# 23 chunks of v and five pairs of their convolution made in the third stage, and the gating of out_s moved to VectorE

### What does this kernel compute?

```python
qkv = conv1x1(W_qkv, x)
q_s, k_s, v_s = jnp.split(qkv, 3, axis=1)
v_s_conv = lax.conv_general_dilated(v_s, W_dw, window_strides=(1, 1), padding='SAME', feature_group_count=c, ...)
attn = jax.nn.softmax(jnp.einsum('bhcn,bhdn->bhcd', q, k) * scale_s, axis=-1)
out_s = jnp.einsum('bhcd,bhdn->bhcn', attn, v).reshape(b, c, h, w)
out_s = conv1x1(W_proj_s, out_s + v_s_conv)
xf = jnp.fft.rfft2(x, norm='ortho')
spatial_weights = conv1x1(W_ff2, jax.nn.gelu(conv1x1(W_ff1, x), approximate=False))
freq_weights = jnp.fft.rfft2(spatial_weights, norm='ortho')
out_f = jnp.fft.irfft2(xf * freq_weights, s=(h, w), norm='ortho')
out_f = conv1x1(W_proj_f, out_f)
gate_f = jax.nn.sigmoid(conv1x1(W_gsf, out_s) + b_gsf[:, None, None])
gate_s = jax.nn.sigmoid(conv1x1(W_gfs, out_f) + b_gfs[:, None, None])
return x + out_s * gate_s + out_f * gate_f
```

### What was edited?

The first 23 chunks of v are made and copied inside the third stage's loop (one in each iteration from the ninth on), and the first five pairs of the convolution take their seed and their 35 VectorE taps there too, two taps an iteration from iteration 14. The other 77 taps are spread over 28 iterations of the last stage. In the last stage every engine's list is put in a new order with smaller lags. VectorE multiplies `out_s`, read from PSUM, by `gate_s`, which GpSimd did from the copy in SBUF; GpSimd keeps its two additions. `out_s` takes two PSUM banks in turn, each free when VectorE has gated it. The softmax steps come earlier. Ten small loads are issued on GpSimd's queue, after the fourth patch load, with a semaphore of their own; their waits go with them.

```diff
@@ -281,9 +281,9 @@
         def x1_again(t): return 4 + t % 2
         def y_in(t): return 6 + t % 2
         def outf_high(t): return 8 + t % 2
-        def outf_low(t): return 2 + t % 2
-        def conv_v(t): return (10, 11, 12, 13, 32, 33)[t % 6]
-        def convs_v(n): return conv_v(2 * n)
+        def outf_low(t): return 10 + t % 2
+        def convs_v(n): return (0, 2, 30, 32, 34)[n % 5]
+        def conv_v(t): return convs_v(t // 2) + t % 2
...
@@ -312,8 +312,14 @@

         def turned_bank(t): return 2 if t < STEPS - 1 else 7

-        no_v = STEPS - 7
-        def v_bank(t): return (0, 7)[t % 2]
+        early_v, early_pairs, v_lag = 23, 5, 9
+        def s_bank(t): return (5, 0)[t % 2]
+
+        frame = plane_a[:, :, :].rearrange("p a b -> p (a b)")[:, PAD - 1:PAD - 1 + H * PAD].rearrange("p (r n) -> p r n", n=PAD)
+
+        def frame_for(n):
+
+            return 2 * n + 3 if 2 * n + 2 < early_v else early_v + 1
...
-            skewed([(0, load_x1), (8, reload_x1), (12, store_y)])
+            skewed([(0, load_x1), (25, reload_x1), (28, store_y)])
...
             def make_v(t):

+                if t == 0:
+                    pe.wait_ge(small_dve, 7)
                 moved(pe, x1_loaded, t)
-                done(pe, v_saved, t, 2)
-                mm(bank[:, v_bank(t), :], weight("v1"), flat(x1_in(t)), start=True, stop=True).then_inc(v_made, 1)
+                done(pe, v_saved, t, 1)
+                mm(bank[:, 7, :], weight("v1"), flat(x1_in(t)), start=True, stop=True).then_inc(v_made, 1)
...
+            skewed([(0, columns), (0, score), (1, rows), (1, at_end(make_mix)), (3, rows_back), (v_lag, before(early_v, make_v))])
...
             def project_s(t):

+                if t == 0:
+                    pe.wait_ge(small_dve, 12)
                 pair_done(pe, conv1, t)
-                done(pe, out_s_done, t, 1)
-                mm(four(bank[:, 5, :]), mix[:, :], rows_of(inner_a, t), start=True, stop=False)
-                mm(bank[:, 5, :], weight("proj_s"), flat(conv_v(t)), start=False, stop=True).then_inc(out_s_made, 1)
+                done(pe, weighted_s, t, 2)
+                mm(four(bank[:, s_bank(t), :]), mix[:, :], rows_of(inner_a, t), start=True, stop=False)
+                mm(bank[:, s_bank(t), :], weight("proj_s"), flat(conv_v(t)), start=False, stop=True).then_inc(out_s_made, 1)

...
-            skewed([(0, after(4, make_v)), (6, columns_back), (7, before(no_v, make_gate_f)), (7, project_f),
-                    (7, after(no_v, make_gate_f)), (6, project_s)])
+            def make_late_v(t):
+
+                if t + early_v < STEPS:
+                    make_v(t + early_v)
+
+            skewed([(0, make_late_v), (0, project_s), (0, columns_back), (0, make_gate_f), (1, project_f)])

...
             def save_v(t):

                 done(act, v_made, t)
-                op(rows_of(inner_a, t), four(bank[:, v_bank(t), :]), ACT.Copy).then_inc(v_saved, 1)
-
-            def make_last_taps_v(t):
-
-
-                if t % 2:
-                    return
-                n, j = t // 2, ACT_TAPS[1][0]
-                if t == 0:
-                    act.wait_ge(frame_cleared, 1)
-                done(act, v_saved, min(t + 2, STEPS - 1))
-                done(act, out_s_made, t + 1, 6)
+                op(rows_of(inner_a, t), four(bank[:, 7, :]), ACT.Copy).then_inc(v_saved, 1)
+
+            def make_seed_v(n):
+
+                j = ACT_TAPS[1][0]
+                act.wait_ge(frame_cleared, frame_for(n))
+                done(act, v_saved, min(2 * n + 2, STEPS - 1))
+                if n >= early_pairs:
+                    done(act, out_s_made, 2 * (n - early_pairs) + 1)
                 op(eight(convs_v(n)), tap_rows(n, j), ACT.Copy, scale=taps1[:, j:j + 1]).then_inc(seeded_v, 1)

-            skewed([(0, exponents), (0, split),
-                    (1, at_end(lambda: save_v(0), lambda: save_v(1))), (1, copy_spec),
-                    (2, at_end(lambda: save_v(2), lambda: make_last_taps_v(0))),
-                    (3, at_end(lambda: save_v(3))), (3, copy_back)])
+            def make_early_seed(t):
+
+                if t % 2 == 0 and t // 2 < early_pairs:
+                    make_seed_v(t // 2)
+
+            def make_late_seed(t):
+
+                if t % 2 == 0 and t // 2 + early_pairs < PAIRS:
+                    make_seed_v(t // 2 + early_pairs)
+
+            skewed([(0, exponents), (0, split), (1, copy_spec), (v_lag + 1, before(early_v, save_v)), (3, copy_back),
+                    (v_lag + 4, make_early_seed)])
...
             def finish_gate_s(t):

                 done(act, outf_made, t)
-                done(act, base_done, t, 2)
+                done(act, weighted_s, t, 2)
                 op(flat(gate_s(t)), bank[:, 4, :], ACT.Sigmoid, bias=vector("b_gfs")).then_inc(gate_s_done, 1)
...
             def copy_out_s(t):

                 done(act, out_s_made, t)
                 done(act, gate_f_made, t, 2)
-                done(act, base_done, t, 2)
-                op(flat(out_s(t)), bank[:, 5, :], ACT.Copy).then_inc(out_s_done, 1)
+                op(flat(out_s(t)), bank[:, s_bank(t), :], ACT.Copy).then_inc(out_s_done, 1)

...
-            skewed([(1, after(4, save_v)), (6, gather_y), (7, copy_outf), (8, before(no_v, finish_gate_f)),
-                    (3, after(2, make_last_taps_v)), (8, finish_gate_s), (8, after(no_v, finish_gate_f)), (7, copy_out_s)])
+            def gather_next_y(t):
+
+                if t + 1 < STEPS:
+                    gather_y(t + 1)
+
+            def save_late_v(t):
+
+                if t + early_v < STEPS:
+                    save_v(t + early_v)
+
+            all_done(act, back_done)
+            gather_y(0)
+            skewed([(0, copy_out_s), (0, gather_next_y), (0, copy_outf), (0, save_late_v), (0, finish_gate_f), (1, finish_gate_s),
+                    (2, make_late_seed)])
...
+            def clear_frame(t):
+
+                if t == 0:
+                    v.memset(plane_a[:, 0, 0:W + 1], 0.0)
+                if t < early_v:
+                    v.memset(frame[:, t * ROWS:(t + 1) * ROWS, 0:2], 0.0).then_inc(frame_cleared, 1)
+
+            def clear_rest():
+
+                v.memset(frame[:, early_v * ROWS:, 0:2], 0.0).then_inc(frame_cleared, 1)
+
+            def add_tap_v(n, m):
+
+                own = DVE_TAPS[1]
+                if m == 0:
+                    dve.wait_ge(frame_cleared, frame_for(n))
+                    dve.wait_ge(seeded_v, n + 1)
+                else:
+                    dve.wait_ge(dve_chain, chain_before(1, n) + m)
+                v.scalar_tensor_tensor(out=eight(convs_v(n)), in0=tap_rows(n, own[m]), scalar=taps1[:, own[m]:own[m] + 1],
+                                       in1=eight(convs_v(n)), op0=ALU.mult, op1=ALU.add
+                                       ).then_inc(dve_chain if m < len(own) - 1 else conv1, 1)
+
+            first_tap = v_lag + 5
+
+            def early_tap(t, k):
+
+                g = 2 * (t - first_tap) + k
+                if 0 <= g < early_pairs * len(DVE_TAPS[1]):
+                    add_tap_v(g // len(DVE_TAPS[1]), g % len(DVE_TAPS[1]))
+
+            def early_tap_one(t):
+                early_tap(t, 0)
+
+            def early_tap_two(t):
+                early_tap(t, 1)
+
+            skewed([(1, split_up_s), (0, early_tap_one), (2, multiply), (0, early_tap_two), (0, softmax), (v_lag, clear_frame),
+                    (1, at_end(clear_rest))])
...
+            late_taps = (PAIRS - early_pairs) * len(DVE_TAPS[1])
+            late_steps = STEPS - 4
+
+            def late_tap(t, k):
+
+                done_before, own = (late_taps * u // late_steps for u in (t, t + 1))
+                for g in range(done_before, own)[k]:
+                    add_tap_v(early_pairs + g // len(DVE_TAPS[1]), g % len(DVE_TAPS[1]))
+
+            def taps_ahead(t):
+                late_tap(t, slice(0, 1))
+
+            def taps_on(t):
+                late_tap(t, slice(1, 2))
+
+            def taps_end(t):
+                late_tap(t, slice(2, None))
+
+            def gate_out_s(t):
+
+                done(dve, gate_s_done, t)
+                done(dve, out_s_done, t)
+                done(dve, y_done, t, 2)
+                v.tensor_tensor(flat(base(t)), bank[:, s_bank(t), :], flat(gate_s(t)), ALU.mult).then_inc(weighted_s, 1)
...
-            skewed([(4, conv_of_v), (6, cut_outf), (4, conv_of_v_on), (8, before_last(gate_out_f)), (4, conv_of_v_end)])
+            skewed([(2, before(late_steps, taps_ahead)), (0, cut_outf), (2, before(late_steps, taps_on)), (1, before_last(gate_out_f)),
+                    (1, before_last(gate_out_s)), (2, before(late_steps, taps_end))])
...
+            def load_rest(t):
+
+                if t != 3:
+                    return
+                for name in VECTORS:
+                    if name != "conv_b":
+                        load_vector(name, small_in)
+                g.dma_start(head_of[:, :], head_of_d).then_inc(small_in, 16)
```

(74 more changed lines are left out.)

3 lines of the change are left out of this document (removed).

### What did one profiled run look like?

The page is one execution under the profiler, slowest core; times in us unless marked ns, Lnnn a source line. Parts: engine busy times, 40 slices in busy tenths (PEclk is TensorE's granted clock), DMA queues, the critical chain, the costliest instruction groups (busy, mean ns, idle before and its releaser), DMA issues.

```text
span 812.0 us, 15868 instructions; the slowest of 8 cores (805.0 to 812.0 us)
## 1 busy us (share of the span) xinstructions
PE 720.9 (89%) x4447; PEld 584.1 (72%) x4447; DVE 628.2 (77%) x893; ACT 449.0 (55%) x1032; POOL 370.1 (46%) x320
## 2 busy tenths in 40 slices
PE   2689999999789999997899999999888888888775
PEld 2678888898579998986799999997444444444443
DVE  5868999995268777874555566555999999999995
ACT  2446666676346666664455555555655455546443
POOL 1000100110025545553255455554287877879786
PEclk9898999999889999999899999999999999999999
DMA  8992333332445555540100000001232332332123
GB/s 187 220 251 79 95 92 103 105 93 70 138 119 175 175 176 176 157 144 27 53 1 2 1 1 1 2 1 56 88 104 79 118 116 79 119 115 91 53 78 105
DMA packets 57012, 78.06 MB, mean 96 GB/s; under 512 B 5848, under 2 KB 24032, under 8 KB 56928
## 3 DMA queue, kind: packets, MB, share of 16 engines
q1 hardware_dynamic: 52256, 68.65, 27.9%
q0 software_dynamic: 4672, 8.39, 4.2%
HBM read 51.86 MB, written 25.17 MB: 95 GB/s over the span
## 4 chain that ended last, share of the span: by engine, by line
PE 66%; DVE 19%; issue 12%; ACT 1%; DMA 1%; DVEq 0%; POOL 0%; ACTq 0%; SPq 0%; POOLq 0%
DVE ring L1117 14%; PE bank L779 7%; PE bank L635 4%; PE bank L693 4%; PE bank L657 3%; PE bank L637 3%; PE bank L670 3%; PE bank L768 3%; PE bank L760 3%; PE bank L746 3%; PE bank L664 3%; PE bank L789 3%; PE bank L788 3%; PE bank L593 3%; PE bank L595 2%
## 5 line engine op out<-in xcount | busy, mean ns | idle before, releaser
L1117 DVE SCALAR_TENSOR_TENSOR ring<-plane_a,taps,ring 128x1024 f32<-128x1024 f32 x112 | 198.9, 1786 | 6.2 <-ACT ring L1015 2.3
L1130 DVE SCALAR_TENSOR_TENSOR ring<-plane_a,taps,ring 128x1024 f32<-128x1024 f32 x105 | 132.8, 1278 | 5.8 <-PE bank L637 3.4
L1414 POOL TENSOR_TENSOR ring_r<-ring,ring_r 128x512 fp32r<-128x512 f32 x31 | 39.9, 1288 | 115.7 <-ACT ring_r L942 115.7
L1406 POOL DMA_DIRECT2D ring_r<-in_patches x32 | 16.9, 534 | 162.1 <-PE bank L637 162.1
L1456 POOL TENSOR_TENSOR ring<-ring 128x512 f32<-128x512 f32 x31 | 58.5, 1886 | 35.7 <-ACT ring L1040 31.8
L1465 POOL TENSOR_TENSOR ring<-ring 128x512 f32<-128x512 f32 x31 | 66.7, 2155 | 16.5 <-DVE ring L1369 16.5
L593 PE MATMUL bank<-ring_r,weights_high 128*128 128x512 f32 x128 | 62.5, 489 | 10.8 <-DVE ring L1369 9.4
L1333 DVE TENSOR_TENSOR ring<-ring,bank 128x260 f32<-128x260 f32 x128 | 45.8, 421 | 33.2 <-ACT ring L993 33.2
L1444 POOL TENSOR_TENSOR ring<-ring 128x260 f32<-128x260 f32 x32 | 23.6, 737 | 95.5 <-DVE ring L1333 95.5
L779 PE MATMUL bank<-ring,squares 128*128 128x260 f32 x256 | 62.9, 389 | 1.4 <-DVE ring L1333 1.4
L1459 POOL TENSOR_TENSOR ring<-ring 128x512 f32<-128x512 f32 x31 | 60.8, 1963 | 6.6 <-POOL ring L1456 6.6
(11 more groups left out here) (172 smaller groups left out, 1948.1 us busy)
## 6 DMA issues: line engine op xcount, KB each, us to landing
ring<-x_scratch SPq DMA_DIRECT2D x64, 256.0 KB, 2.9
ring_r<-in_patches POOLq DMA_DIRECT2D x32, 256.0 KB, 3.0
q_scratch<-ring SPq DMA_DIRECT2D x32, 256.0 KB, 2.0
ring<-q_scratch SPq DMA_DIRECT2D x32, 256.0 KB, 3.1
ring<-in_x SPq DMA_DIRECT2D x32, 256.0 KB, 3.8
x_scratch<-ring SPq DMA_DIRECT2D x32, 256.0 KB, 2.5
out<-ring SPq DMA_DIRECT2D x32, 256.0 KB, 3.0
plane_a<-in_x SPq DMA_DIRECT2D x14, 512.0 KB, 10.2
```

The lines of the kernel that those rows point to most:

```text
L1117: ins = v.scalar_tensor_tensor(out=eight(slots), in0=tap_rows(t // 2, own[m]), scalar=taps[:, own[m]:own[m] + 1], in1=eight(slots if m els ...
L1130: v.scalar_tensor_tensor(out=eight(parts(n)), in0=tap_rows(n, own[m]), scalar=taps0[:, own[m]:own[m] + 1], in1=eight(parts(n) if m else se ...
```

### How long did it take before?

| | before |
|---|---|
| median of the runs | 814.67 us (814.22 to 815.21) |
| the profiled execution, its span | 813.53 us, 812.0 us |
| PE (TensorE matmul) busy | 720.9 us, 89% |
| DVE (VectorE) busy | 628.2 us, 77% |
| ACT (ScalarE) busy | 449.0 us, 55% |
| POOL (GpSimd) busy | 370.1 us, 46% |
| taps of the first convolution (L1130, VectorE) | 105, mean 1278 ns |
| taps of the convolution of v (L1117, VectorE) | 112, mean 1786 ns |
| GpSimd's three operations of a chunk (L1456, L1459, L1465) | 31 each, mean 1886, 1963, 2155 ns |
| ScalarE's copy of out_s (L1047) | 32, mean 598 ns |
| share of the chain that ended last | PE 66%, DVE 19%, waiting for nothing shown 12% |

### What happened to the run time?

The edit cost 3.0% of the run time.

The changed kernel takes 839.97 us (837.34 to 840.32) where the kernel before takes 814.44 us (812.75 to 815.21) beside it. The ratio is 1.0305, 95% interval 1.0288 to 1.0323: slower. Some executions of the kernel before and of the experiments were disturbed, up to 902 us; the ratios and intervals here leave them out, the medians of the experiments don't.

The account below looks back on a forecast made before the run. It took a loop in the last stage, from gating to project_s, as the bound: third stage to 585 us, then about 245 us (204 + 24 + 8 + 9), 830 us; predicted 829 us, range 803 to 852 us.

Parts of the forecast that it names:

- The third stage: Third stage, bound by TensorE: with 19 more v at 0.85 us it ends some 17 to 20 us later, about 585 us.
- Room for two taps an iteration: Third stage: VectorE, busy 116.5 us, has room for two taps an iteration, though little.
- the small loads: Start of the kernel: the small loads change a microsecond or two.
- by work alone: Last stage: if VectorE's work alone counted, it would end near 803 us with its tail.
- The 205 us of work: Last stage: VectorE would need about 205 us after 35 taps leave (64 us less) and 32 gatings come (22 us more).
- The loop: Last stage: project_s waits for the gating two chunks before, through copies, cut_outf, a tap and gate_out_f; 7.3 us an iteration.
- The clock: Last stage: after TensorE's idle gaps its clock falls, and project_s grows by up to 1.7 us; 8 us in all.
- The sum: Last stage: 28 iterations at 7.3 us, four at 6, 8 for the clock, 9 of tail: about 245 us, to 830.
- the 585 us of the sum: End of the third stage, from which the last stage's about 245 us were counted.
- my 6: Last stage: four iterations were put at 6 us each, 24 us, beside 28 at 7.3 us.
- The tail: End of the last stage: 9 us of tail, added after the iterations and the clock.

### Why was the prediction right, and where it was off?

**The main cause.** The last stage got no shorter although VectorE lost 35 taps there (from the first to the last project_s it grew by 10.7 us on core 0 and by 13.1 us in the mean of the eight cores), because the new order ties each chunk's projection (project_s, TensorE) to the gating of out_s on VectorE two chunks before, which frees its PSUM bank. That made a loop of 7.35 us a chunk over TensorE, ScalarE and VectorE: TensorE idled 54.5 us ahead of 29 of the 32 projections, each time released by that gating. With a third bank for out_s, and no work changed, the kernel took 809.75 us in place of 839.97; with the gating back on GpSimd, so that the bank is free after ScalarE's copy, it took 794.34. The loss that the loop didn't let the last stage pay back is the third stage's, which TensorE bounds. On core 0 it grew by 22.1 us: 19 more v at 0.86 us are 16.3 of them, and an iteration in which VectorE waits for the first early seed is 4.0.

**The third stage.** I said that it ends 17 to 20 us later, for 19 more v at 0.85 us. These are 16 us; the rest of the range had no term. The stage took 22.1 us more on core 0 and 21.5 us in the mean of the eight cores. A v costs what I said: an iteration with one takes 6.19 us and one before the change 5.33, and it is 6.19 us with two early taps beside the v as it is without them. What the sum left out is one iteration of 10.19 us, from one column transform to the next:

```profile
456.05 1.05 PE L759 MATMUL bank<-squares,plane_b 128*128 128x128 f32 x8
...
457.18 1.28 DVE L1357 SCALAR_TENSOR_TENSOR ring<-plane_a,taps,ring 128x1024 f32<-128x1024 f32 x1 [3.47 <-ACT ring L1012]
...
466.24 1.05 PE L759 MATMUL bank<-squares,plane_b 128*128 128x128 f32 x8
```

VectorE's first early tap waits 3.47 us for its seed (L1012), which ScalarE has last in its list, and the work behind the tap comes late: 4.0 us. That the size came out near my range is luck in this part, as the wait was not in it. Room for two taps an iteration is there only as long as a v makes the iteration longer: with 12 of the v moved back to the last stage, the iterations with taps and no v took 5.71 us, not 5.33.

**The start.** I gave the small loads a microsecond or two. The third stage began 5.6 us sooner in the mean of the eight cores (2.3 on core 0), as a wait of 6.25 us of VectorE for TensorE in the first stage (L1101 in the kernel before) is gone. No run has this part of the change alone.

**VectorE's work is not what binds.** I said that by work alone the last stage would end near 803 us, and that the loop would prevent it. The 205 us of work that I gave VectorE don't follow from the terms beside them, as 226 less 64 plus 22 is 184; they are near 77 taps at 1.84 us and 96 operations at 0.68, which are 207. VectorE was busy 171 of 242 us from the first to the last project_s, with the tap at 1.52 us, and the kernel with the gating on GpSimd, with the same taps each longer (1.81 against 1.52 us), was 45.6 us faster.

**The loop.** I estimated 7.3 us a turn, and it is 7.35. I named the branch over ScalarE's copies, cut_outf, a tap and gate_out_f. That branch is not the one that ends last: a second one, project_s, the copy of out_s, gate_f and project_f on TensorE and then gate_s on ScalarE, is 0.2 us longer, which the next gating shows by starting 0.83 us after gate_out_f and not 0.6. With the tap taken out of the first branch the kernel took 844.71 us: no gain, as gate_out_f then waited 1.05 us for project_f. The loop, its entry and its length were right; the branch was the wrong one of two that are nearly as long.

**The clock.** I said that the clock would fall after the gaps, and allowed 8 us. Project_s starts at 721.32, at 728.67 and, in the chain of waits, at:

```profile
737.35 1.10 PE bank L844 x2
```

From 721.32 to 728.67 is a turn at full clock, 7.35 us; the next, to 737.35, has the end of project_s and columns_back at the lower clock (0.52 from 730 to 732 us) and takes 8.68. Five of the 23 turns from 622.64 to 798.95 us are so, 6.7 us.

**What was too small.** The sum came to 830 us against 838.2 us of the profiled span. The step that failed is the sum over the chunks, 236 us for 32 of them: it counted the loop alone and left out what holds single chunks. On the slowest core the third stage ended 4.1 us sooner than the 585 us of the sum, as it had begun sooner, and from the first to the last project_s the 31 turns took 241.8 us (581.88 to 823.68) where the sum has 230. The largest part is the start, where the first late tap waits for its seed, which ScalarE has last in its list:

```profile
594.23 1.10 PE L844 MATMUL bank<-plane_a,mix 128*128 128x512 f32 x2 [0.93 <-DVE ring L1406]
...
600.34 1.14 ACT L1012 ACTIVATE ring<-plane_a,taps 128x1024 f32<-128x1024 f32 x1
601.58 1.28 DVE L1357 SCALAR_TENSOR_TENSOR ring<-plane_a,taps,ring 128x1024 f32<-128x1024 f32 x1 [7.50 <-ACT ring L1012]
...
606.00 2.05 PE L844 MATMUL bank<-plane_a,mix 128*128 128x512 f32 x2 [5.49 <-DVE ring L1406]
```

Project_s of the fourth chunk comes 11.8 us after that of the third (594.23 to 606.00), since the seed (L1012) is made only at 600.34: 4.4 us over a turn of 7.35. That is read from the rows; no run moves the seed. One turn near the end waited 1.3 us for the last tap of all, the clock took some 10 us and not 8 (the turns after 606.00 and after 814.97 had it too, 1.9 and 1.35 us), and a turn without taps near the end took no less than one with them, as TensorE's branch needs no tap: 1.35 us above my 6. The tail was right: I had 15 us from the last project_s, and it took 14.5 (823.68 to 838.2).

### What carries over to other kernels?

When work is taken off the engine that bounds a stage, follow the waits that free its buffers in the new order before counting the work: here a loop over a bank was as long as the bound it replaced, and its two branches were so close that shortening one won nothing. A buffer should be freed by the engine that is done with it first (a copy by ScalarE) or have one slot more; a third bank was worth 30 us without any change of work. Where the work of a stage begins behind a value that one engine makes last in its list, the start costs too: the two first seeds held VectorE back, for 4.0 us in one stage and 4.4 us in the next.

### What did the runs show of the hardware that was not expected?

On the slowest core of the changed kernel 19 turns between 652.47 and 798.95 us began with the same gap of TensorE of 1.92 to 2.02 us ahead of project_s, and in five of them the clock fell to its lower level behind it, so a repeated short gap costs now and then, 1.33 us each time. With 12 of the v moved into the last stage the gap was 1.06 to 1.48 us in 17 turns in a row, the turns were as long (7.34 to 7.36 us most of them), and the clock was granted in full throughout (1.00 from 603.99 to 730.38 us on core 0). A tap of 128x1024 takes 1.28 us alone and 1.9 us in the mean when three stand beside two GpSimd additions, and such an addition 1.27 us alone and 2.0 to 2.1 beside taps. Three taps in a row there cost more than one in the middle of a waiting path.
